# Even spread of side work over a quad's groups, and one reduction in place of five adds, in an interaction network's largest layer

### Which function is being tuned?

```python
xk = x                                   # x: batch x 39 x 16
for idx, s in enumerate([128, 128, 128]):
    w = weights[idx].reshape(39, fields[idx], s)      # fields: 39, 128, 128
    out = jnp.einsum('bid,bjd,ijs->bsd', x, xk, w) + biases[idx][None, :, None]
    outs.append(out)
    xk = out
z = jnp.sum(jnp.concatenate(outs[1:], axis=1), axis=-1)
h = jnp.concatenate([z, dense_ctx], axis=1)
h = jnp.maximum(h @ W_top1 + b_top1, 0.0)
h = jnp.maximum(h @ W_top2 + b_top2, 0.0)
y = h @ W_top3
```

### Which lines change?

The tables move: layer-0 tiles stood at groups 14 to 28, two groups apart for the most part, and now stand at 1, 6, 11, 16, 21, 26 and 31; grams stood at 2, 5, 8 and 12 and stand at 3, 8, 13 and 18; the turned x goes from 10 to 5; layer 2 goes from three fields at every second group from 15 on to two at every group from 20 on. VectorE's five adds become one `tensor_reduce` over a rearranged view of `m`, whose innermost axis is the leaf: the next element that it reads lies 128 f32 (512 B) further on. `split_v` no longer stands between the first and the second add, but behind the first scaling of the block, and the scaling of group 4 stands behind the whole sum, where two small adds followed it before.

```diff
-STEPS = 5
-L0_AT = {14: 0, 16: 1, 18: 2, 20: 3, 22: 4, 24: 5, 28: 6}
-GRAM_AT = {2: 0, 5: 1, 8: 2, 12: 3}
-TURN_X_AT = 10
-LAYER2_AT = {15 + 2 * n: range(3 * n, 3 * n + 3) for n in range(F // 3)}
+L0_AT = {1 + 5 * n: n for n in range(TILES)}
+GRAM_AT = {3: 0, 8: 1, 13: 2, 18: 3}
+TURN_X_AT = 5
+LAYER2_AT = {20 + n: range(2 * n, min(2 * n + 2, F)) for n in range(20)}
...
-            def add(q, c, step, first=False):
-
-                b, half = q * QBLOCKS + c, LEAVES >> (step + 1)
-                mm = m[:, c % 2, :, :]
-                if step == 0:
-                    dve.wait_ge(act_scaled, (b + 1) * NA + RING)
-                    dve.wait_ge(dve_scaled, (b + 1) * ND + 1)
-                else:
-                    dve.wait_ge(summed, (b + 2) * STEPS + step)
-                if step < STEPS - 1:
-                    out, a, e = mm[:, 0:half, :], mm[:, 0:half, :], mm[:, half:2 * half, :]
-                else:
-                    if not first:
-                        dve.wait_ge(g_made, (q - 1) * QBLOCKS + c + 1)
-                    out, a, e = y[:, c, :], mm[:, 0, :], mm[:, 1, :]
-                nc.vector.tensor_tensor(out, a, e, ALU.add).then_inc(summed, 1)
+            def reduce(q, c, first=False):
+
+                b = q * QBLOCKS + c
+                dve.wait_ge(act_scaled, (b + 1) * NA + RING)
+                dve.wait_ge(dve_scaled, (b + 1) * ND + 1)
+                if not first:
+                    dve.wait_ge(g_made, (q - 1) * QBLOCKS + c + 1)
+                nc.vector.tensor_reduce(y[:, c, :], m[:, c % 2, :, :].rearrange("p i s -> p s i"), mybir.AxisListType.X,
+                                        ALU.add).then_inc(summed, 1)
...
-                    if sums:
-                        add(*before, 0)
-                    if c == 3 and ahead > 0:
-                        split_v(q + 1, 1 - par)
-                    if sums:
-                        add(*before, 1)
-                        add(*before, 2)
+                    if c > 0 or n > 0:
+                        reduce(*before, n == 0 or (n == 1 and c == 0))
                     scale(q, par, c, 4)
-                    if sums:
-                        add(*before, 3)
-                        add(*before, 4, first)
...
                     if c == 2:
                         diagonal(q, par, n == 0)
+                    if c == 3 and ahead > 0:
+                        split_v(q + 1, 1 - par)
```

More of the change, by code:

```diff
@@ L322, in gram @@
             def gram(q, c, first=False):
-                pe.wait_ge(summed, (q * QBLOCKS + c + 3) * STEPS)
+                pe.wait_ge(summed, q * QBLOCKS + c + 3)
                 pe.wait_ge(xd_ready, q + 1)
@@ L460, in scale @@
                     act.wait_ge(x_ready, q + 1)
-                    act.wait_ge(summed, (b + 1) * STEPS)
+                    act.wait_ge(summed, b + 1)
                 act.wait_ge(t_ready, b * GROUPS + n + 1)
@@ L505, in quad @@
                     keep_z(seg - 1, q)
-            act.sem_inc(summed, 2 * STEPS)
+            act.sem_inc(summed, 2)
             act.wait_ge(b2_ready, 1)
@@ L521, in _ @@
             quads(pair, last_pair)(act)
-            act.wait_ge(summed, (QUADS * QBLOCKS + 2) * STEPS)
+            act.wait_ge(summed, QUADS * QBLOCKS + 2)
             act.wait_ge(mlp_in, 7 * 16)
@@ L609, in quad @@
                     before = (q, c - 1) if c else (q - 1, QBLOCKS - 1)
-                    sums = c > 0 or n > 0
-                    first = n == 0 or (n == 1 and c == 0)
-                    if sums:
-                        add(*before, 0)
-                    if c == 3 and ahead > 0:
-                        split_v(q + 1, 1 - par)
-                    if sums:
-                        add(*before, 1)
-                        add(*before, 2)
+                    if c > 0 or n > 0:
+                        reduce(*before, n == 0 or (n == 1 and c == 0))
                     scale(q, par, c, 4)
-                    if sums:
-                        add(*before, 3)
-                        add(*before, 4, first)
                     if c < 3 and ahead > 0:
@@ L647, in _ @@
             quad(QUADS - 1, 1, ahead=0)
-            for step in range(STEPS):
-                add(QUADS - 1, 3, step)
+            reduce(QUADS - 1, 3)
 def _pair_rows():
```

### What did one profiled run look like?

How to read it: one execution, slowest core, us unless ns; L and a number is a source line. 1 busy time by engine, 2 the same in 40 slices (tenths; PEclk the granted TensorE clock), 3 DMA queues, 4 the chain that set the end, 5 groups by cost and what they waited for, 6 DMA issues and landing times.

```text
span 1406.5 us, 22673 instructions
## 1 busy us (share of the span) xinstructions
PE 1296.5 (92%) x5072; PEld 929.0 (66%) x5072; DVE 1099.8 (78%) x1957; ACT 1146.9 (82%) x4186; POOL 472.5 (34%) x386
## 2 busy tenths in 40 slices
PE   1899999999999999999999999999999999999898
PEld 0566666766676666666686666666677666666653
DVE  3588988888768888888858888898867898888810
ACT  1699888988778988889858889999868999898912
POOL 7775433333432333444421444443313440000000
PEclk9999999999999999999999999999999999999999
DMA  5632222222112222222112222212221211211000
GB/s 172 160 81 53 57 56 63 64 64 64 41 28 62 64 64 63 53 56 52 49 47 63 55 56 53 53 50 57 61 63 38 52 51 55 59 57 33 1 1 0
DMA packets 60217, 79.86 MB, mean 57 GB/s; under 512 B 12859, under 2 KB 25936, under 8 KB 60156
## 3 DMA queue, kind: packets, MB, share of 16 engines
q1 hardware_dynamic: 46504, 72.91, 18.0%
q0 software_dynamic: 11264, 2.70, 2.4%
q10 hardware_dynamic: 2388, 3.60, 0.8%
HBM read 74.00 MB, written 5.12 MB: 56 GB/s over the span
## 4 chain that ended last, share of the span: by engine, by line
PE 59%; ACT 23%; DVE 8%; issue 7%; POOL 1%; DMA 1%; ACTq 0%; SPq 0%; DVEq 0%
ACT m L464 21%; PE pv L302 12%; PE pt L318 11%; PE pt L320 11%; PE pt L319 11%; PE px L339 5%; PE pg L328 5%; DVE m L593 5%; DVE m L574 3%; ACT g L471 1%; PE px L294 1%; PE pt L415 1%; POOL looked L270 1%; PE pt L351 1%; PE pt L353 1%
## 5 line engine op out<-in xcount | busy, mean ns | idle before, releaser
L464 ACT ACTIVATE m<-pt,x 128x128 f32<-128x128 f32 x3968 | 1085.6, 477 | 163.5 <-PE pt L320 154.4
L318 PE MATMUL pt<-w1h,vh 128*128 128x512 f32 (+1 forms) x1280 | 631.0, 493 | 34.0 <-DVE m L574 32.1
L270 POOL DMA_INDIRECT looked<-tables_dram,idx_now x330 | 432.3, 1310 | 674.3 <-DMA xt_dram<-looked 579.5
L593 DVE TENSOR_TENSOR m<-m 128x2048 f32<-128x2048 f32 (+3 forms) x512 | 591.7, 1156 | 13.2
L320 PE MATMUL pt<-w1h,vl 128*128 128x512 f32 (+1 forms) x1280 | 499.6, 390 | 0.0
L319 PE MATMUL pt<-w1l,vh 128*128 128x512 f32 (+1 forms) x1280 | 499.0, 390 | 0.0
L574 DVE SCALAR_TENSOR_TENSOR m<-pt,x,m 128x128 f32<-128x128 f32 x1024 | 287.5, 344 | 182.5 <-PE pt L320 180.7
L318 PEld LDWEIGHTS pt<-w1h,vh 128*128 128x128 f32 x1280 | 241.0, 188 | 151.7 <-issue 56.7
L319 PEld LDWEIGHTS pt<-w1l,vh 128*128 128x128 f32 x1280 | 242.2, 189 | 99.7 <-issue 52.2
L320 PEld LDWEIGHTS pt<-w1h,vl 128*128 128x128 f32 x1280 | 240.9, 188 | 51.6
L302 PE MATMUL pv<-pairs,w 117*128 117x512 f32 x448 | 231.1, 599 | 4.7 <-DVE pairs L557 4.7
(11 more groups left out here) (38 smaller groups left out, 169.6 us busy)
## 6 DMA issues: line engine op xcount, KB each, us to landing
pairs<-xt_dram SPq DMA_DIRECT2D x224, 234.0 KB
fields<-xt_dram SPq DMA_DIRECT2D x32, 234.0 KB
looked<-tables_dram,idx_now POOLq DMA_INDIRECT x330
xt_dram<-looked SPq DMA_DIRECT2D x64, 53.6 KB
xrow<-xt_dram SPq DMA_DIRECT2D x32, 78.0 KB
xt_dram<-looked SPq DMA_DIRECT2D x32, 48.8 KB
pairs<-wt_dram SPq DMA_DIRECT2D x2, 512.0 KB, 4.8
w<-w_dram ACTq DMA_DIRECT2D x1, 409.5 KB
```

What stands on the lines that cost most here:

```text
L270: nc.gpsimd.indirect_dma_start(out=looked[:, par, n, :], out_offset=None, in_=t["tables"], in_offset=bass.IndirectOffsetOnAxis(ap=rows[:, ...
L318: pe.matmul(out, vh[:, par, pts], w1h[:, cols], start=True, stop=False)
L464: ins = nc.scalar.activation(m[:, c % 2, leaf(i), :], pt[:, n % BANKS, k * S:(k + 1) * S], ACT.Copy, scale=x[:, par, c, i:i + 1])
L593: nc.vector.tensor_tensor(out, a, e, ALU.add).then_inc(summed, 1)
```

### What were the times without the change?

| | |
|---|---|
| median of 3 runs | 1405.59 us (1404.19 to 1406.07) |
| the profiled execution's own time, its span | 1408.65 us, 1406.5 us |
| TensorE busy | 1296.5 us (92%) |
| ScalarE busy | 1146.9 us (82%) |
| VectorE busy | 1099.8 us (78%) |
| the chain that ended last | PE 59%, ACT 23%, DVE 8%, issue 7% |
| granted TensorE clock, mean | 0.996 |
| one quad of the steady part (same VectorE instruction, 180.42 to 219.41 us) | 38.99 us |

### What was expected?

No engine alone bounded the old 39 us quad; with the stepping read VectorE would, at 43.6 us plus little waiting. About 135 us over 28 quads and a few in three layer-2 quads gave 1545 us, range 1340 to 1600.

### Did it help?

Change in run time: +11.9%.

The changed kernel takes 1572.67 us (median of 4 runs, 1572.28 to 1574.24) against 1405.76 us: 1.1192 times, 95% interval 1.1173 to 1.1211, so 167 us slower. The time lies within the stated range and above the forecast of 1545 us.

The account below looks back on a forecast made before the run.

Parts of the forecast that it names:

- The forecast that VectorE would set the pace: Steady quad: four stepping reductions, 29 us, and 14.4 us of other VectorE work make 43.6 us, longer than the old 39.
- The forecast's limit for a sum: VectorE's reduction per block: above about 5.6 us it makes VectorE longer than the spread's quad of 37.2 us.
- the quad's growth: Steady quad: VectorE's 43.6 us plus little waiting makes it 4.6 to 5 us longer than 39, in 28 quads.
- The factor of 1.7 for a read without neighbours: VectorE's reduction: a stepping read costs 1.7 times the row's 1.04 ns an element, so 7.3 us a block.
- The strongest way to be wrong: VectorE's stepping read runs at the row's 1.04 ns and the spread's gain stays: 1350 us; faster had chance 0.42.
- The time stated for a fast read: Whole kernel: 1350 us if VectorE's reduction reads at 1.04 ns an element and the spread's gain stays.
- The gain of the spread: Spreading layer-0 tiles overlaps TensorE and ScalarE: quad near 37.2 us, 1.8 us less in some 28 quads, about 50 us.

### Why was the prediction right: the stepping read made VectorE the slowest engine?

- **The main cause.** Each block's sum is one VectorE reduction that reads 4096 f32 in each partition, each leaf 512 B behind the last. It takes 7.39 us, where the five adds took 4.92 us. The same instruction over neighbours took 4.42 us and the whole kernel then 1332.2 us (one run), against 1572.7; over runs of two neighbours, 4.42 us and 1330.4 us (one run). So the order of the reads alone costs 240 us. A quad has four such sums, 4 x 2.97 = 11.9 us; 3.75 us of that VectorE had free with the fast read (busy 32.56 of 36.31 us), and the rest, about 8.1 us, is nearly all of the difference between the quads (44.55 - 36.31 = 8.24 us).
- **The forecast that VectorE would set the pace** held. It was put at 43.6 us of work in a quad, from four sums of 7.3 us and 14.4 us of other work. Measured: 7.39 us a sum, 44.12 us of work in a quad of 44.55; over 31 quads 1364.8 of 1406.3 us (windows below). The forecast's limit for a sum that keeps VectorE within a quad of 37.2 us, about 5.6 us, should read 5.7, (37.2 - 14.4) / 4; nothing hangs on it.
- **The size of the slowing** was short by 28 us (1545 forecast, 1573 measured). One mis-sized term is the quad's growth, forecast at 4.6 to 5 us: the steady quad read here grew by 44.55 - 38.99 = 5.56 us. In it three small pieces make up the excess over the 43.6 us: 4 x 0.09 us in the sums, 0.15 us of other work, and 0.43 us in which VectorE still stood idle. This is not all of the 28 us. From VectorE's product of x and the diagonal mask in the first quad to the one in the last, 31 quads, the trace before has 1254.4 us and the one after 1406.3, so 152 us more, where the forecast had about 139 for as many (28 quads, and three with layer 2): 12.5 us short, and no more, since the two quads over which each layer 2 is spread grew by only some 5 us together. Another 12 us came in what lies ahead of and behind these 31 quads, which the forecast put at nothing; the last 3 us are the difference between the profiled executions and the medians. The windows, before and after (window: width, busy us and instructions of PE, PEld, DVE, ACT, POOL, then granted clock, DMA share, GB/s):

```profile
70.94:1325.36 1254.42, 1187.90 (x4751) 868.07 (x4750) 1053.38 (x1885) 1096.04 (x4044) 419.76 (x338) 1.00 0.21 54
79.56:1485.86 1406.30, 1242.99 (x4744) 895.71 (x4742) 1364.83 (x1390) 1111.76 (x4035) 322.27 (x329) 0.96 0.18 48
```

- **The factor of 1.7 for a read without neighbours** was a choice between one and two, since no row before had such a read, and the whole forecast hung on it: at a factor of one the forecast would have been 1350 us. The stated chances (0.56 for slower, 0.42 for faster) and the range of 1340 to 1600 us, which had room for either outcome, say how open it was; as far as the rows before go, that it came out so near is luck. Taking the 0.15 us off each sum that the 2048-wide add has beyond 2048 x 1.04 ns, I estimate (7.39 - 0.15) / 4096 = 1.77 ns an element, 1.7 times the 1.04 ns of neighbours. The forecast's 7.3 us a sum is short by about this fixed part: 1.7 x 1.04 ns x 4096 is 7.24 us, and 7.39 with the 0.15. The Trainium skill, "Vector Engine (DVE) Microarchitecture Reference", section "Measured stream behaviour on trn2", gives 1.73 ns a column for an instruction with two sources of which one hops 4 KiB at every element, and the full rate for runs of two adjacent words. The 1.77 ns and the 4.42 us over runs of two, here with one source and a step of 512 B, agree with it.
- **The strongest way to be wrong,** that a reduction with one source and one word written for 32 read would run at 1.04 ns even with the step, with 1350 us for the kernel, fell for the read. The Trainium skill, in the same page and section, reports a one-source read that alternated between two regions at every element at the full rate, which speaks for that way. This reduction, with 32 leaves in turn, did not behave so: 7.39 us, where the full rate gave 4.42. The time stated for a fast read was near: 1332 us.
- **The gain of the spread,** forecast at about 50 us, is there and was hidden. With the new places and order and the five adds kept, the kernel took 1363.5 us against 1406.3, 43 us less, the quad 37.45 us for a forecast of 37.2. With the reduction but the old places it took 1589.0 us, 16 us more than with both. With VectorE as the slowest engine about a third of the gain was left.
- **The reduction as an instruction is not to blame.** At 4.42 us for 4096 elements it costs per element what the adds cost, 1.04 ns, and would replace five adds of 4.74 + 0.29 = 5.03 us in a row; the kernel with the fast reduction, which forms other sums, was 31 us faster than the one with the spread and the adds.

The five adds in a row leave TensorE waiting where the fast reduction doesn't. The waits of both kernels from 60 to 350 us (engine line waited for: us in total, times, longest), first with the spread and five adds, then with the reduction over neighbours:

```profile
DVE m L573 <- PE pt L319: 14.8, 14, 1.2
...
PE pt L317 <- DVE m L573: 9.0, 8, 1.3
ACT m L463 <- PE pt L319: 8.2, 30, 0.5
```

```profile
DVE m L573 <- PE pt L319: 23.6, 16, 1.8
...
ACT m L463 <- PE pt L319: 3.3, 14, 0.3
```

TensorE's 9.0 us of waits for VectorE's scalings have no line of their own in the second kernel's matmuls (over the whole execution 34.0 us against 2.3); VectorE waits longer for TensorE instead, 23.6 us against 14.8.

What stays open: only a step of 512 B was measured, so nothing is said of other steps; a layout of the leaves that gives the right sums from runs of two was not tried, and what its writes would cost is not known.

### What carries over to other kernels?

Before a chain of contiguous instructions is folded into one, look at the order in which the one reads: here a step of 512 B at every f32 made each element cost about 1.77 ns in place of 1.04, and two neighbours at a time cost no more than reading in order of address (4.42 us a sum both times). Price the instruction against the slack of its own engine in the stretch (4.9 us a quad here, 1.2 us a block), since an engine off the path becomes the path as soon as that is spent. Where a change has two parts, time them apart: this one held a gain of 43 us and a loss of 183 us (beside the old places) to 209 us (beside the new), four to five times as large.

### What did the runs show of the hardware?

- A step of 512 B behind every second element cost VectorE nothing, and behind every element 2.97 us in 4096: 4.42 us and 7.39 us.
- TensorE's granted clock fell after one of two waits of like length, and not after the other. Where TensorE went on at 212.96 after waiting 1.85 us for a scaling, the grant was 0.50 (1.2 GHz) from 213.80 to 216.50, and a matmul over 512 columns took 0.63 us in place of 0.40; where it went on at 224.45 after 1.96 us, the grant stayed at 1.00 (2.4 GHz). Windows as above:

```profile
213.80:216.50 2.70, 2.70 (x8) 2.07 (x7) 2.67 (x6) 1.14 (x4) 0.00 (x0) 0.50 0.02 6
224.40:227.00 2.60, 2.55 (x10) 1.91 (x11) 2.60 (x7) 1.39 (x6) 2.29 (x2) 1.00 0.07 12
```

- Over the whole execution the mean grant was 0.961, and 0.996 before. The clock can explain little of the loss: VectorE was busy 44.12 us of the steady quad's 44.55, which leaves 0.43 us for all else.
